# Ramps of hat batches on VectorE, with seven units of four hat batches, in an audio tower on one core

## The chip, the core and the metric

The kernel runs on one core of a Trainium2 chip. Five engines run their own instruction streams and meet through semaphores: TensorE (PE in the profile, with its weight loads as PEld), VectorE (DVE), ScalarE (ACT), GpSimd (POOL) and SyncE (SP, which here only issues DMAs). Each engine takes its instructions in the order in which they were written; one that waits holds up all behind it. The metric is the device time of one execution in microseconds.

## The reference

The input is 128 batches of 750 rows of 64 channels. Each batch is cut into 46 windows of 16 rows. A convolution gives each row of a window an offset `dx` and a weight offset `dy`; each row is then read at a fractional position, between two neighbours:

```python
px = base[None] + dx
x0 = jnp.floor(px)
frac = px - x0
v0 = _gather_cols(xt, x0i, l)
v1 = _gather_cols(xt, x0i + 1, l)
wy = jnp.maximum(0.0, 1.0 - jnp.abs(dy))
val = wy[:, None] * ((1.0 - frac)[:, None] * v0 + frac[:, None] * v1)
out = jnp.einsum('bckw,dck->bwd', val, w_def) + b_def
```

With a class token in front that makes 47 tokens of 128 features a batch. Behind it come a layer norm and attention whose scores have an added term (a small network with a tanh on each pair of tokens), then a second layer norm, eight experts of which each token takes the best two, and a shared expert. Both add to the tokens.

## The kernel before

The 128 batches are worked in 16 units of 8 (`NB`). All is in fp32. Within a unit the eight batches get their `val` rows in two ways.

*By gathers.* GpSimd issues indirect DMAs (L386), 12 for each pair of batches, 128 rows each, into `G`, which has two buffers, one for each parity of the unit. VectorE's `combine` (L644, L645, L649) weights the two neighbours, adds them and turns the sum into `VT`. A unit has up to three such pairs (`GP`), so 36 gathers.

*By hats.* For the other batches the read between neighbours is a product of matrices: a row at position r counts with the hat max(0, 1 - |px - r|). SyncE spreads the positions `px` over all partitions (`PXB`, for the extra batches `PXE`) and loads the rows of x (`XN`, `XNE`). A batch is done in two halves. For each half ScalarE makes three distances |px - r| (L445, 128x736 each) into one of two buffers `HT` and then turns the whole buffer into hats, Relu(1 - d) (L455, 128x2208, called the ramp here). TensorE multiplies rows and hats (`dense`, L853), 48 matmul records a half, into bank 0. VectorE's `dense_out` (L671) multiplies the result by `wy` into `VT`.

Two batches of every unit go by hats. In the units that `FULLER` names, four do, and those have two gathered pairs, 24 gathers, in place of three. I call them fuller units, the others ordinary. `dense_before(u)` counts hat batches before unit u. Then the token matmuls (`b3`, L795) take all of `VT`, and attention and experts follow.

GpSimd does nothing but gathers after its opening memsets. For a pair it waits for the positions (`idx`, made by VectorE in `places`, L584) and for the buffer (`g_free`).

The order of each engine is written by hand. `ORDER` lists the pieces of one step for each engine; `AHEAD` and `SHIFTED` say how many units ahead of the step's number a piece works. On ScalarE `h0` to `h3` and `k0` to `k11` are the distances and ramps in turn; on VectorE `c` is combine, `n` dense_out, `g` the weighting of an expert, `a4` the positions; on TensorE `n0` to `n7` are the halves of the hat batches; on SyncE `y0` loads XN (and XNE), `q0` spreads positions.

Of the kernel before, what the change touches and what calls it, by code (L numbers as in the profile page):

```python
# [51 lines left out]
FIRST = ("near", "place")  # L52


AHEAD = {"m": 0, "e": 0, "r": -1, "f": -2, "g": -2, "d": -2, "c": 1, "b": 1, "n": 1, "h": 2, "k": 1, "a": 3, "p": 3,
         "q": 3, "y": 3, "x": 4, "w": -1}
SHIFTED = {
    "tensor": {"n0": 2, "m0": 1},
    "vector": {"n0": 2, "g0": -1, "n1": 2, "m1": 1, "r7": 0, "g1": -1, "r8": 0, "m2": 1, "g2": -1, "m3": 1, "g3": -1, "m4": 1, "r10": 0, "g4": -1, "r11": 0, "n2": 2, "r12": 0, "r6": 0, "c0": 2, "c1": 2, "c2": 2, "r13": 0},
# [3 lines left out]
ORDER = {  # L63
    "tensor": ("fs m1 r7 n1 f0 r8 ds d8 m2 r9 f1 m3 n2 r10 m4 f2 n3 d0 m5 m51 f3 n4 m52 d1 r11 n5 f4 "
               "d2 f5 r12 d3 n6 n7 f6 b3 d4 f7 a3 d5 a4 d6 d7 m0 n0").split(),
    "scalar": ("k0 fs r7 k1 f0 k2 r9 f1 m3 k3 k4 m41 m4 k5 f2 k6 m5 m51 k7 k8 f3 k9 m52 f4 k10 k11 f5 h0 r12 "
               "h1 h2 f6 h3 f7 a3 r6 a4 m0").split(),
    "vector": ("n3 g5 r14 b3 g6 r6 g7 a4 d8 r7 c0 m1 r8 n0 m2 g0 c1 m3 g1 m4 r10 g2 c2 n1 g3 n2 r11 g4 r12 r13").split(),
    "sync": ("y0 w0 p0 q0 x0 e0 e1 e2 d9").split(),
}  # L70

ORDERS = {
    -3: {**ORDER, "sync": ("y0 x0 p0 q0").split()},
    -2: {**ORDER, "scalar": ("a3 a4 h0 h1 h2 h3").split(), "sync": ("x0 y0 p0 q0").split()},
}


# [19 lines left out]
def audio_tower(nc, x, turned, consts, pw, est, shares, out):  # L97
# [4 lines left out]
    with ctx:  # L102
# [164 lines left out]
        @block.sync  # L267
        def _(sp):
            def load_x(m, h):

                u = 2 * m + h
                if u == 0:
                    return
                sp.wait_ge(off_full, u)
                sp.dma_start(XT[:, :, :], turned[u]).then_inc(x_in, 16)

            def write_positions(m, h):

                u = 2 * m + h
                sp.wait_ge(pw_ready, u + 1)  # L280
                for r, t in ((1, rowx), (0, roww)):
                    q = 32 * (1 - r) + 8
                    first = 0 if u in FULLER else 1
                    dst = pw[u, r].rearrange("e (t c) -> t e c", t=K)
                    sp.dma_start(dst[:, first:2, :], t[q:q + K, first:2, :]).then_inc(pw_out, 16)

            def spread_positions(m, h):

                u = 2 * m + h
                sp.wait_ge(pw_out, 2 * 16 * (u + 1))  # L290
# [4 lines left out]
                if u in FULLER:
                    v = fuller_before(u)
                    if v:
                        sp.wait_ge(dense_read, dense_before(FULLER[v - 1] + 1))
                    sp.dma_start(PXE[:, :], pw[bass.ds(u, 1), 1, 0].broadcast_to([128, NG * WP * 8])).then_inc(pxx_in, 16)
                    wy = pw[bass.ds(u, 1), 0, 0].rearrange("a (g n) -> g a n", g=NG)  # L300
                    for g in range(NG):
                        sp.dma_start(WYE[32 * g:32 * g + 32, :], wy[g].broadcast_to([32, WP * 8])).then_inc(wyx_in, 16)

            def load_rows(m, h):

                u = 2 * m + h
                if not (isinstance(m, int) and m == 0):
                    sp.wait_ge(dense_read, dense_before(u - 1))
                sp.dma_start(XN[h][:, :, :], x[bass.ds(NB * u + GB, 2), :].rearrange(
                    "b (p n) -> p b n", p=128)).then_inc(xn_in[h], 16)  # L310
                if u in FULLER:
                    v = fuller_before(u)
                    if v:
                        sp.wait_ge(dense_read, dense_before(FULLER[v - 1] + 1))
                    sp.dma_start(XNE[:, :, :], x[NB * u + GB - 2:NB * u + GB, :].rearrange(
                        "b (p n) -> p b n", p=128)).then_inc(xnx_in, 16)

            def spread_shares(m, h):

                u = 2 * m + h  # L320
                sp.wait_ge(c_ready, u + 1)
                for j in range(RN):
                    sp.dma_start(shares[u, :, RT * j:RT * j + RT], cwT[h][32 * j:32 * j + E, 0:RT]).then_inc(share_out, 16)
                sp.wait_ge(share_out, 16 * RN * (u + 1))
                for i in range(2):
                    wait(sp, ge_ready, 8 * (u - 1) + 4 * i + 4)
                    src = shares[u:u + 1, 4 * i:4 * i + 4].rearrange("a e n -> a (e n)")
                    sp.dma_start(CB[:, 4 * i:4 * i + 4, :].rearrange("p e n -> p (e n)"),
                                 src.broadcast_to([128, 4 * COLS])).then_inc(share_in[i], 16)

            def write_estimate(a):
                def piece(m, h):
                    u = 2 * m + h
                    sp.wait_ge(est_ready, 2 * u + a + 1)
                    dst = est[bass.ds(u, 1), a].rearrange("u g p k -> p (u g) k")
                    sp.dma_start(dst, EST[0:128:4, a, :].rearrange("p (g k) -> p g k", k=S)).then_inc(est_out, 16)
                return piece

            def read_estimate(m, h):
                u = 2 * m + h  # L340
                src = est[bass.ds(u, 1)].rearrange("u a g (j b) k -> (u a g j) (b k)", j=4)
                sp.wait_ge(est_out, 2 * 16 * (u + 1))
                sp.dma_start(SC[:, :, 0:S], src[0:S, 0:COLS].rearrange("q (b k) -> q b k", k=S)).then_inc(est_in, 16)

            def store(m, h):
                u = 2 * m + h
                sp.wait_ge(h2_ready, u + 1)
                sp.dma_start(out[u], OUTS[h][:, :]).then_inc(out_done[h], 16)

            sp.dma_start(XT[:, :, 0:RCOLS], turned[0, :, :, 0:RCOLS]).then_inc(x_first, 16)  # L350
            sp.dma_start(XT[:, :, RCOLS:XCOLS], turned[0, :, :, RCOLS:XCOLS]).then_inc(x_in, 16)
            pieces = {"x0": load_x, "w0": spread_shares, "p0": write_positions, "q0": spread_positions, "y0": load_rows, "d9": store,
                      "e0": write_estimate(0), "e1": write_estimate(1), "e2": read_estimate}
# [41 lines left out]
        def _(act):  # L395
# [36 lines left out]
            def hats(b, half):  # L432
# [13 lines left out]
                                       src.rearrange("p (g n w i) -> p i g n w", g=NG, n=4, i=2)[:, bb, :, :, 0:W],  # L446
                                       ACT.Abs, bias=cs["lneg"][:, 3 * half + c:3 * half + c + 1]).then_inc(abs_ready, 1)

                def values(m, h):
                    u = 2 * m + h  # L450
                    if b >= 2 and u not in FULLER:
                        return
                    act.wait_ge(abs_ready, 3 * (2 * (dense_before(u) + b) + half + 1))
                    rows_ = HT[half][:, :, :, :].rearrange("p c g n -> p (c g n)")
                    act.activation(rows_, rows_, ACT.Relu, bias=1.0, scale=-1.0).then_inc(hat_ready, 1)  # L455

                return distances, values
# [61 lines left out]
            def hidden(e):  # L519
                def piece(m, h):  # L520
# [10 lines left out]
            pieces = {"m0": squares(0), "m3": m3, "m41": value_rows, "m4": m4, "m5": m5, "m51": estimates(0), "m52": estimates(1),  # L531
                      "r6": m6, "r7": m7, "r9": squares(1), "r12": m12,
                      "fs": shared_hidden, "a3": offsets_out, "a4": row_hats}
            pieces.update({f"{'hkkk'[b]}{4 * max(b - 1, 0) + 2 * half + i}": hats(b, half)[i]
                           for b in range(4) for half in range(2) for i in range(2)})
            pieces.update({f"f{e}": hidden(e) for e in range(E)})
            first_offsets_out()
            steps("scalar", pieces, -3, -2)
# [12 lines left out]
        def _(dve):  # L551
# [77 lines left out]
            def combine(bp):  # L629
# [20 lines left out]
                                  VAL[:, :, :].rearrange("p (t n) (c i) -> p t (n c) i", t=WG, i=32)).then_inc(vt_ready, 1)  # L650
                return piece

            def dense_out(b):
                def piece(m, h):
                    u = 2 * m + h
# [12 lines left out]
                    wait(dve, tok_full, u)  # L668
                    wy = src.rearrange("p (n w i) -> p i n w", n=4, i=2)[:, b % 2, :, 0:W]
                    for c in range(2):  # L670
                        ins = dve.tensor_tensor(dst[:, c], got[:, c], wy, ALU.mult)  # L671
                    ins.then_inc(dense_read, 1)
                    if b == 3:
                        dve.wait_ge(dense_read, dense_before(u + 1))
# [413 lines left out]
```

## Time and profile before

| | us |
|---|---|
| median of 3 runs | 785.95 (784.53 to 786.19) |
| profiled execution, its own time | 781.12 |
| its span, first to last instruction | 779.3 |

| engine | busy us | share of the span |
|---|---|---|
| TensorE | 689.1 | 88% |
| ScalarE | 612.6 | 79% |
| VectorE | 514.7 | 66% |
| GpSimd | 514.3 | 66% |

Busy time leaves out waits and the issue of DMAs. Matmuls are pipelined, so TensorE's share is not a share of its peak. In the rows further on, a number in brackets behind an instruction is the idle time of its engine just before it, and what ended it.

### The profile page before, as it was taken

What the parts mean: (1) busy time and instruction counts of PE and PEld (TensorE: products, weight loads), DVE (VectorE), ACT (ScalarE), POOL (GpSimd) and SP (SyncE); (2) the same over time, 40 slices, a digit from 0 to 9 for tenths busy, and PEclk for the clock granted to TensorE, in tenths of its full rate; (3) what the DMA queues carried; (4) which work ended last, traced back from release to release, by engine and by line L of the source; (5) the groups of instructions that cost most, each with busy time, mean ns of one, the idle gap of its engine ahead of it and who ended that gap; (6) DMA issues with size and microseconds to landing.
All of it is one profiled execution on the core that took longest, in us unless ns stands there. A gap on an engine that the chain in (4) does not pass through costs nothing.

```text
span 779.3 us, 18068 instructions
## 1 busy us (share of the span) xinstructions
PE 689.1 (88%) x7000; PEld 416.7 (53%) x7000; DVE 514.7 (66%) x1304; ACT 612.6 (79%) x1064; POOL 514.3 (66%) x540
## 2 busy tenths in 40 slices
PE   3447887889988999999989999999979999999897
PEld 1234544454744747464655647474745656565454
DVE  3321948666653879797844879797926979686653
ACT  2798788777988979797998888897999797973542
POOL 4777777777777777777775777777776777730000
PEclk9999989898999999999999999999999999999989
DMA  7942536563624546484724555585626453412022
GB/s 241 316 164 77 184 84 186 181 233 111 232 56 156 197 120 233 115 308 100 259 55 156 188 140 213 149 276 141 216 57 192 157 174 99 146 33 93 24 86 99
DMA packets 55735, 121.63 MB, mean 156 GB/s; under 512 B 27361, under 2 KB 38369, under 8 KB 53473
## 3 DMA queue, kind: packets, MB, share of 16 engines
q1 hardware_dynamic: 38464, 85.50, 31.3%
q0 software_dynamic: 16896, 34.64, 17.1%
q8 instruction: 55, 0.90, 0.5%
q10 hardware_dynamic: 288, 0.34, 0.1%
q14 instruction: 32, 0.25, 0.1%
HBM read 115.75 MB, written 4.67 MB: 155 GB/s over the span
## 4 chain that ended last, share of the span: by engine, by line
PE 56%; ACT 18%; POOL 12%; issue 6%; DMA 4%; DVE 3%; SPq 0%; DVEq 0%; POOLq 0%; ACTq 0%
POOL G L386 12%; PE bank L853 11%; PE bank L965 9%; PE bank L977 8%; PE bank L795 8%; ACT HT L445 8%; ACT HT L455 6%; PE bank L813 3%; PE bank L881 2%; DMA XT<-in_turned 2%; PE bank L869 2%; PE bank L889 2%; PE bank L930 2%; PE bank L822 1%; PE bank L947 1%
## 5 line engine op out<-in xcount | busy, mean ns | idle before, releaser
L386 POOL DMA_INDIRECT G<-in_x,idx x528 | 512.3, 970 | 176.2 <-issue 157.9
L445 ACT ACTIVATE HT<-PXB,c_near 128x736 f32<-128x736 f32 x192 | 173.2, 969 | 1.8 <-PE bank L853 1.5
L455 ACT ACTIVATE HT<-HT 128x2208 f32<-128x2208 f32 x80 | 163.3, 2041 | 0.9
L853 PE MATMUL bank<-HT,XN 128*32 128x184 f32 x3072 | 138.0, 329 | 15.1 <-ACT HT L455 14.4
L853 PEld LDWEIGHTS bank<-HT,XN 128*32 128x32 f32 x3072 | 96.1, 112 | 60.9 <-issue 34.2
L965 PE MATMUL bank<-Z,c_experts 128*128 128x376 f32 x288 | 122.9, 510 | 0.0
L524 ACT ACTIVATE HE<-bank,c_mats 128x376 f32<-128x376 f32 x128 | 73.0, 570 | 54.3 <-PE bank L965 53.9
L977 PE MATMUL bank<-GE,c_experts 128*128 128x376 f32 x256 | 106.9, 509 | 6.7 <-DVE GE L760 6.7
L760 DVE TENSOR_TENSOR GE<-HE,CB 128x376 f32<-128x376 f32 x128 | 69.3, 544 | 56.1 <-ACT HE L524 46.1
L644 DVE TENSOR_TENSOR G<-G,bank 128x1536 f32<-128x1536 f32 x44 | 76.9, 1748 | 24.4 <-DMA G<-in_x,idx 23.9
L795 PE MATMUL bank<-VT,c_mats 128*128 128x380 f32 x256 | 87.0, 494 | 1.4 <-DVEq L676 1.3
L965 PEld LDWEIGHTS bank<-Z,c_experts 128*128 128x128 f32 x288 | 50.6, 194 | 37.5 <-issue 16.3
L977 PEld LDWEIGHTS bank<-GE,c_experts 128*128 128x128 f32 x256 | 43.6, 190 | 48.8 <-DVE GE L760 17.0
L795 PEld LDWEIGHTS bank<-VT,c_mats 128*128 128x128 f32 x256 | 49.6, 195 | 36.8 <-issue 4.3
L853 PE MATMUL bank<-HT,XNE 128*32 128x184 f32 x768 | 38.0, 353 | 17.1 <-ACT HT L455 15.6
L498 ACT ACTIVATE SC<-SC,smx 47x47 f32<-47x47 f32 x128 | 40.7, 324 | 5.1 <-DVE smx L709 5.1
L649 DVE STREAM_TRANSPOSE VT<-VAL 128x768 f32<-128x768 f32 x44 | 43.1, 978 | 1.5
L445 ACT ACTIVATE HT<-PXE,c_near 128x736 f32<-128x736 f32 x48 | 43.9, 989 | 0.0
L645 DVE TENSOR_TENSOR VAL<-G 128x768 f32<-128x768 f32 x44 | 42.2, 959 | 1.5
L853 PEld LDWEIGHTS bank<-HT,XNE 128*32 128x32 f32 x768 | 26.4, 120 | 30.7 <-ACT HT L455 14.9
L697 DVE TENSOR_TENSOR TH<-hq,bank 128x1128 f32<-128x1128 f32 (+1 forms) x32 | 41.5, 1302 | 0.5
L475 ACT ACTIVATE TH<-TH 128x1128 f32<-128x1128 f32 (+1 forms) x32 | 35.6, 1120 | 7.2 <-DVE TH L697 7.1
(128 smaller groups left out, 836.8 us busy)
## 6 DMA issues: line engine op xcount, KB each, us to landing
CB<-shares SPq DMA_DIRECT2D x32, 752.0 KB
XT<-in_turned SPq DMA_DIRECT2D x15, 1536.0 KB
PXB<-pw SPq DMA_DIRECT2D x16, 768.0 KB, 4.8
G<-in_x,idx POOLq DMA_INDIRECT x528
XN<-in_x SPq DMA_DIRECT2D x16, 384.0 KB, 3.5
WYB<-pw SPq DMA_DIRECT2D x64, 48.0 KB
PXE<-pw SPq DMA_DIRECT2D x4, 768.0 KB
out<-OUTS SPq DMA_DIRECT2D x16, 188.0 KB, 6.9
```

The costliest lines, as they stand in the source:

```text
L386: pool.indirect_dma_start(out=G[h][:, col, :], out_offset=None, in_=x.rearrange("b (l c) -> (b l) c", c=C), in_offset=bass.IndirectOffsetO ...
L445: act.activation(HT[half][:, c, :, :].rearrange("p g (n w) -> p g n w", n=4), src.rearrange("p (g n w i) -> p i g n w", g=NG, n=4, i=2)[:, ...
L455: act.activation(rows_, rows_, ACT.Relu, bias=1.0, scale=-1.0).then_inc(hat_ready, 1)
L524: act.activation(HE[e % 4][:, :], cols(up_bank(u, e + 1)), ACT.Relu, bias=cs["fb1"][:, e:e + 1]).then_inc(he_ready, 1)
L644: chain(dve.tensor_tensor(pairs, pairs, awp[:, k0:k0 + n, :].unsqueeze(3).broadcast_to([128, n, 2, C]), ALU.mult))
L645: dve.tensor_tensor(VAL[:, :, :], pairs[:, :, 0, :], pairs[:, :, 1, :], ALU.add).then_inc(g_free, 1)
L649: dve.transpose(VT[:, :, 96 * bp:96 * bp + 96].rearrange("p q (t i) -> p t q i", i=32), VAL[:, :, :].rearrange("p (t n) (c i) -> p t (n c) ...
L760: dve.tensor_tensor(GE[e % 4][:, :], HE[e % 4][:, :], CB[:, e, :], ALU.mult).then_inc(ge_ready, 1)
L795: mm = pe.matmul(bank[0][:, 0:TOK], wdef[:, q, :], VT[:, q, :], start=(q == 0), stop=(q == KP - 1))
L853: mm = pe.matmul(bank[0][32 * g:32 * g + 32, HW * c:HW * c + HW], rows_[:, bb, C * ch + 32 * c:C * ch + 32 * c + 32], HT[half][:, k, g, :] ...
L965: pe.matmul(cols(up_bank(u, k)), w1e[:, e, :], Z2[h][:, :], start=True, stop=True).then_inc(up_full, 1)
L977: pe.matmul(cols(4), w2e[:, e, :], HS[:, 0:COLS] if e == E else GE[e % 4][:, :], start=(e == E), stop=(e == E - 1)).then_inc(down_done, 1)
```

## The change

`FULLER` has seven units in place of four: 0, 2, 4, 6, 8, 10 and 12. There are 46 hat batches in place of 40, and 41 gathered pairs (492 gathers) in place of 44 (528).

ScalarE makes only the distances. The ramp of every half moves to VectorE (`ramps`, pieces `j0` to `j7`), as min(d - 1, 0) in one instruction of one source, in place in `HT`. That is the hat with its sign turned, so `dense_out` multiplies by -1 as well, with scalar_tensor_tensor.

The loads for the extra batches (XNE, PXE, four of WYE) become a piece of their own, `z0`, on SyncE behind `x0`, two units ahead; they were parts of `y0` and `q0`, three ahead. The tables are written anew for these pieces.

```diff
-FULLER = (0, 4, 8, 12)
+FULLER = (0, 2, 4, 6, 8, 10, 12)
...
-    "sync": ("y0 w0 p0 q0 x0 e0 e1 e2 d9").split(),
+    "sync": ("y0 w0 p0 q0 x0 z0 e0 e1 e2 d9").split(),
...
+            def load_extra(m, h):
+
+                u = 2 * m + h
+                if u not in FULLER:
+                    return
+                sp.wait_ge(pw_out, 2 * 16 * (u + 1))
+                if fuller_before(u):
+                    sp.wait_ge(dense_read, dense_before(FULLER[fuller_before(u) - 1] + 1))
+                sp.dma_start(XNE[:, :, :], x[NB * u + GB - 2:NB * u + GB, :].rearrange(
+                    "b (p n) -> p b n", p=128)).then_inc(xnx_in, 16)
+                sp.dma_start(PXE[:, :], pw[bass.ds(u, 1), 1, 0].broadcast_to([128, NG * WP * 8])).then_inc(pxx_in, 16)
+                wy = pw[bass.ds(u, 1), 0, 0].rearrange("a (g n) -> g a n", g=NG)
+                for g in range(NG):
+                    sp.dma_start(WYE[32 * g:32 * g + 32, :], wy[g].broadcast_to([32, WP * 8])).then_inc(wyx_in, 16)
...
-                def values(m, h):
-                    u = 2 * m + h
-                    if b >= 2 and u not in FULLER:
-                        return
-                    act.wait_ge(abs_ready, 3 * (2 * (dense_before(u) + b) + half + 1))
-                    rows_ = HT[half][:, :, :, :].rearrange("p c g n -> p (c g n)")
-                    act.activation(rows_, rows_, ACT.Relu, bias=1.0, scale=-1.0).then_inc(hat_ready, 1)
...
+            def ramps(b, half):
+                def piece(m, h):
+                    u = 2 * m + h
+                    if b >= 2 and u not in FULLER:
+                        return
+                    dve.wait_ge(abs_ready, 3 * (2 * (dense_before(u) + b) + half + 1))
+                    rows_ = HT[half][:, :, :, :].rearrange("p c g n -> p (c g n)")
+                    dve.tensor_scalar(rows_, rows_, 1.0, 0.0, ALU.subtract, ALU.min).then_inc(hat_ready, 1)
+                return piece
...
-                        ins = dve.tensor_tensor(dst[:, c], got[:, c], wy, ALU.mult)
+                        ins = dve.scalar_tensor_tensor(dst[:, c], got[:, c], -1.0, wy, ALU.mult, ALU.mult)
```

GpSimd, the first seven units, before. A row is one unit's gathers; the digit behind G is the buffer:

```order
L386 DMA G0<-in_x,idx0 128x128 x24
L386 DMA G1<-in_x,idx1 128x128 x36
L386 DMA G0<-in_x,idx0 128x128 x36
L386 DMA G1<-in_x,idx1 128x128 x36
L386 DMA G0<-in_x,idx0 128x128 x24
L386 DMA G1<-in_x,idx1 128x128 x36
L386 DMA G0<-in_x,idx0 128x128 x36
```

The same place after:

```order
L387 DMA G0<-in_x,idx0 128x128 x24
L387 DMA G1<-in_x,idx1 128x128 x36
L387 DMA G0<-in_x,idx0 128x128 x24
L387 DMA G1<-in_x,idx1 128x128 x36
L387 DMA G0<-in_x,idx0 128x128 x24
L387 DMA G1<-in_x,idx1 128x128 x36
L387 DMA G0<-in_x,idx0 128x128 x24
```

Every even unit up to the twelfth has 24 gathers now; units 13, 14 and 15 keep 36.

VectorE, in an ordinary step, before, from the attention's residual (h1) to the second combine:

```order
L719 TENSOR_TENSOR h11<-bank5,h01 128x376
L671 TENSOR_TENSOR VT<-bank0,WYB1 128x4x46 x2
L625 TENSOR_TENSOR Z<-SQHC,bank7 128x8x47
L760 TENSOR_TENSOR GE0<-HE0,CB 128x376
L644 TENSOR_TENSOR G1<-G1,bank1 128x1536
L645 TENSOR_TENSOR VAL<-G1 128x768
L649 STREAM_TRANSPOSE VT<-VAL 128x3x8x32
```

After:

```order
L721 TENSOR_TENSOR h11<-bank5,h01 128x376
L652 TENSOR_SCALAR HT0<-HT0 128x2208
L673 SCALAR_TENSOR_TENSOR VT<-bank0,WYB1 128x4x46 x2
L617 TENSOR_TENSOR Z<-SQHC,bank7 128x8x47
L762 TENSOR_TENSOR GE0<-HE0,CB 128x376
L652 TENSOR_SCALAR HT1<-HT1 128x2208
L636 TENSOR_TENSOR G1<-G1,bank1 128x1536
L637 TENSOR_TENSOR VAL<-G1 128x768
L641 STREAM_TRANSPOSE VT<-VAL 128x3x8x32
```

Two ramps stand among the read-out, the layer norm, an expert and the combine. There are four in an ordinary unit and eight in a fuller one.

ScalarE, near the end of a step, before. HE is an expert's hidden layer, eg the gate:

```order
L445 ACTIVATE HT0<-PXB0,c_near 128x736 x3
L511 ACTIVATE eg<-lg 128x24
L455 ACTIVATE HT0<-HT0 128x2208
L445 ACTIVATE HT1<-PXB0,c_near 128x736 x3
L524 ACTIVATE HE2<-bank3,c_mats 128x376
L455 ACTIVATE HT1<-HT1 128x2208
L524 ACTIVATE HE3<-bank2,c_mats 128x376
```

After:

```order
L446 ACTIVATE HT0<-PXB0,c_near 128x736 x3
L504 ACTIVATE eg<-lg 128x24
L446 ACTIVATE HT1<-PXB0,c_near 128x736 x3
L517 ACTIVATE HE2<-bank3,c_mats 128x376
L517 ACTIVATE HE3<-bank2,c_mats 128x376
```

The two ramps are gone and the distances stand closer.

## Rows read from the trace of the kernel before

**Rows 1.** The page's busy times by engine, and GpSimd's busy tenths in 40 slices.

```profile
PE 689.1 (88%) x7000; PEld 416.7 (53%) x7000; DVE 514.7 (66%) x1304; ACT 612.6 (79%) x1064; POOL 514.3 (66%) x540
POOL 4777777777777777777775777777776777730000
```

**Rows 2.** Waits of GpSimd: us in total, times, longest us.

```profile
POOL G L386 <- issue: 157.9, 518, 0.3
POOL G L386 <- DVE idx L584: 18.3, 10, 7.7
```

**Rows 3.** The costliest groups: count, busy us, mean ns of one, idle before.

```profile
L386 POOL DMA_INDIRECT G<-in_x,idx x528 | 512.3, 970 | 176.2 <-issue 157.9
...
L455 ACT ACTIVATE HT<-HT 128x2208 f32<-128x2208 f32 x80 | 163.3, 2041 | 0.9
...
L760 DVE TENSOR_TENSOR GE<-HE,CB 128x376 f32<-128x376 f32 x128 | 69.3, 544 | 56.1 <-ACT HE L524 46.1
L644 DVE TENSOR_TENSOR G<-G,bank 128x1536 f32<-128x1536 f32 x44 | 76.9, 1748 | 24.4 <-DMA G<-in_x,idx 23.9
...
L649 DVE STREAM_TRANSPOSE VT<-VAL 128x768 f32<-128x768 f32 x44 | 43.1, 978 | 1.5
...
L645 DVE TENSOR_TENSOR VAL<-G 128x768 f32<-128x768 f32 x44 | 42.2, 959 | 1.5
```

**Rows 4.** GpSimd's timeline: start us, us, idle before; its first gathers and its last.

```profile
10.30 1.09 POOL L386 DMA_INDIRECT G<-in_x,idx  x1 [7.71 <-DVE idx L584]
...
14.18 0.94 POOL L386 DMA_INDIRECT G<-in_x,idx  x1 [0.30 <-issue]
...
689.45 1.56 POOL L386 DMA_INDIRECT G<-in_x,idx  x1 [0.30 <-issue]
```

**Rows 5.** Busy us by engine in an ordinary and a fuller unit's stretch.

```profile
327.40:367.20 39.80, 38.94 (x393) 23.75 (x396) 32.54 (x80) 33.31 (x63) 30.35 (x32) 1.00 0.63 205
367.20:421.70 54.50, 49.32 (x585) 30.25 (x588) 30.51 (x83) 53.15 (x80) 41.40 (x44) 0.97 0.49 150
```

**Rows 6.** The chain: start us, us; token matmuls of units 0 and 15, one half.

```profile
68.21 5.36 PE bank L795 x16
...
253.77 2.01 PE bank L853 x48
...
704.25 5.12 PE bank L795 x16
```

**Rows 7.** VectorE's groups by form: read-outs, and small one-source operations.

```profile
L767 DVE SCALAR_TENSOR_TENSOR OUTS<-bank,c_mats,h 128x376 f32<-128x376 f32 x16 | 9.7, 609 | 6.0 <-PE bank L977 5.6
...
L606 DVE TENSOR_SCALAR ry<-ishift 94x4 int32<-94x4 int32 x32 | 5.3, 166 | 1.1
...
L671 DVE TENSOR_TENSOR VT<-bank,WYE 128x184 f32<-128x184 f32 x16 | 4.9, 344 | 31.8 <-PE bank L853 31.7
...
L780 DVE TENSOR_SCALAR least<-c_mats 128x64 f32<-128x64 f32 x1 | 0.2, 196 | 0.0
```

**Rows 8.** Timeline, gathers with the VectorE operations that met them, three places.

```profile
292.22 0.94 POOL L386 DMA_INDIRECT G<-in_x,idx  x1 [0.30 <-issue]
...
292.69 0.18 DVE L582 TENSOR_SCALAR rr<-px 128x36 f32<-128x36 f32 x1
...
336.90 0.96 DVE L645 TENSOR_TENSOR VAL<-G 128x768 f32<-128x768 f32 x1
337.44 1.23 POOL L386 DMA_INDIRECT G<-in_x,idx  x1 [0.31 <-issue]
...
465.13 0.95 POOL L386 DMA_INDIRECT G<-in_x,idx  x1 [0.30 <-issue]
...
465.65 0.43 DVE L582 TENSOR_SCALAR rr<-px 128x36 f32<-128x36 f32 x1
```

**Rows 9.** SyncE's timeline: the load of XT and the next issue.

```profile
432.79 0.42 SPq L275 DMA_DIRECT2D XT<-in_turned  x1
...
448.12 2.03 SPq L336 DMA_DIRECT2D est<-SQHC  x2
```

More of the change, by code:

```diff
@@ L52 @@
 FIRST = ("near", "place")
-AHEAD = {"m": 0, "e": 0, "r": -1, "f": -2, "g": -2, "d": -2, "c": 1, "b": 1, "n": 1, "h": 2, "k": 1, "a": 3, "p": 3,
-         "q": 3, "y": 3, "x": 4, "w": -1}
+AHEAD = {"m": 0, "e": 0, "r": -1, "f": -2, "g": -2, "d": -2, "c": 1, "b": 1, "n": 1, "h": 2, "k": 1, "j": 2, "a": 3, "p": 3,
+         "q": 3, "y": 3, "z": 2, "x": 4, "w": -1}
 SHIFTED = {
@@ L65 @@
                "d2 f5 r12 d3 n6 n7 f6 b3 d4 f7 a3 d5 a4 d6 d7 m0 n0").split(),
-    "scalar": ("k0 fs r7 k1 f0 k2 r9 f1 m3 k3 k4 m41 m4 k5 f2 k6 m5 m51 k7 k8 f3 k9 m52 f4 k10 k11 f5 h0 r12 "
-               "h1 h2 f6 h3 f7 a3 r6 a4 m0").split(),
-    "vector": ("n3 g5 r14 b3 g6 r6 g7 a4 d8 r7 c0 m1 r8 n0 m2 g0 c1 m3 g1 m4 r10 g2 c2 n1 g3 n2 r11 g4 r12 r13").split(),
-    "sync": ("y0 w0 p0 q0 x0 e0 e1 e2 d9").split(),
+    "scalar": ("k2 fs r7 f0 k3 r9 f1 m3 k4 m41 m4 f2 k5 m5 m51 k6 f3 m52 f4 k7 f5 h0 r12 "
+               "h1 f6 f7 a3 r6 a4 m0").split(),
+    "vector": ("n3 g5 r14 b3 g6 j0 r6 g7 j1 a4 d8 r7 c0 m1 r8 j2 n0 m2 g0 j3 c1 m3 g1 m4 j4 r10 g2 n1 j5 c2 g3 j6 n2 r11 j7 g4 r12 r13").split(),
+    "sync": ("y0 w0 p0 q0 x0 z0 e0 e1 e2 d9").split(),
 }
@@ L73 @@
     -3: {**ORDER, "sync": ("y0 x0 p0 q0").split()},
-    -2: {**ORDER, "scalar": ("a3 a4 h0 h1 h2 h3").split(), "sync": ("x0 y0 p0 q0").split()},
+    -2: {**ORDER, "vector": ("a4 j0 j1 c0 j2 n0 j3 c1 j4 n1 j5 c2 j6 n2 j7").split(), "scalar": ("a3 a4 h0 h1").split(), "sync": ("z0 x0 y0 p0 q0").split()},
 }
@@ L294, in spread_positions @@
                     sp.dma_start(WYB[h][32 * g:32 * g + 32, :], wy[g].broadcast_to([32, WP * 8])).then_inc(wy_in[h], 16)
[L295 to L302, printed above, removed]
             def load_rows(m, h):
@@ L310, in load_rows @@
                     "b (p n) -> p b n", p=128)).then_inc(xn_in[h], 16)
[L311 to L316, printed above, removed]
+            def load_extra(m, h):
[11 more added lines that the diff above has]
+                    sp.dma_start(WYE[32 * g:32 * g + 32, :], wy[g].broadcast_to([32, WP * 8])).then_inc(wyx_in, 16)
             def spread_shares(m, h):
@@ L351, in _ @@
             sp.dma_start(XT[:, :, RCOLS:XCOLS], turned[0, :, :, RCOLS:XCOLS]).then_inc(x_in, 16)
-            pieces = {"x0": load_x, "w0": spread_shares, "p0": write_positions, "q0": spread_positions, "y0": load_rows, "d9": store,
+            pieces = {"x0": load_x, "w0": spread_shares, "p0": write_positions, "q0": spread_positions, "y0": load_rows, "z0": load_extra, "d9": store,
                       "e0": write_estimate(0), "e1": write_estimate(1), "e2": read_estimate}
@@ L447, in distances @@
                                        ACT.Abs, bias=cs["lneg"][:, 3 * half + c:3 * half + c + 1]).then_inc(abs_ready, 1)
-                def values(m, h):
-                    u = 2 * m + h
-                    if b >= 2 and u not in FULLER:
-                        return
-                    act.wait_ge(abs_ready, 3 * (2 * (dense_before(u) + b) + half + 1))
-                    rows_ = HT[half][:, :, :, :].rearrange("p c g n -> p (c g n)")
-                    act.activation(rows_, rows_, ACT.Relu, bias=1.0, scale=-1.0).then_inc(hat_ready, 1)
-                return distances, values
+                return distances
             def squares(ln):
@@ L533, in _ @@
                       "fs": shared_hidden, "a3": offsets_out, "a4": row_hats}
-            pieces.update({f"{'hkkk'[b]}{4 * max(b - 1, 0) + 2 * half + i}": hats(b, half)[i]
-                           for b in range(4) for half in range(2) for i in range(2)})
+            pieces.update({f"{'hkkk'[b]}{2 * b + half}": hats(b, half) for b in range(4) for half in range(2)})
             pieces.update({f"f{e}": hidden(e) for e in range(E)})
@@ L772, in _ @@
             pieces.update({f"n{b}": dense_out(b) for b in range(4)})
+            pieces.update({f"j{2 * b + half}": ramps(b, half) for b in range(4) for half in range(2)})
             pieces.update({f"g{e}": weighted(e) for e in range(E)})
```

## The prediction

> **What bounds the kernel now.** I read the page's busy shares first, then who GpSimd waits for, then GpSimd's own timeline at both ends, then busy time by stretch, and last the chain. Busy shares alone name TensorE (88%) and leave GpSimd at 66% [rows 1]. The waits correct that: 518 of the 528 gathers stand only behind an issue gap, 157.9 us in all, 0.305 each, and GpSimd waited for positions (`idx`) ten times, 18.3 us with 7.7 of them at the very start [rows 2]. So a gather costs 0.970 + 0.305 = 1.275 us of GpSimd's queue [rows 2, 3], and 528 of them make 673 us. The first starts at 10.3 us and the last ends at 689.45 + 1.56 = 691.0 [rows 4], 680.7 us later: GpSimd has about 7.8 us of real idleness in the whole run. Its tenths read 7 in nearly every slice because the gap isn't counted as busy.
>
> TensorE is as tight in an ordinary unit: 38.94 us busy of 39.80, VectorE 32.54, ScalarE 33.31. In a fuller unit (one with four batches by hats) the stretch is 54.5 us and ScalarE is busy for 53.15 of it, TensorE for 49.32 [rows 5]. So the kernel rests on three things: ScalarE in fuller units, TensorE in ordinary ones, GpSimd all along. At the end GpSimd is on time to the microsecond: its last gather ends at 691.0, and the token matmuls of unit 15 start at 704.2 [rows 4, 6]. From the last gather to the end of the span are 779.3 - 691.0 = 88.3 us, from the token matmuls 75.
>
> **The change part by part.**
>
> *ScalarE's ramps go.* 80 ramps of 2.04 us leave it, 163 us [rows 3]. An ordinary unit falls to 33.3 - 4 x 2.04 = 25.2 us, a fuller one to 53.2 - 8 x 2.04 = 36.8 [rows 3, 5]. ScalarE then sets no pace; fuller units are TensorE's.
>
> *Three more fuller units.* TensorE gets 6 more batches of two halves; a half takes 2.01 us in line [rows 6]. A fuller unit on TensorE alone is 38.9 + 4 x 2.01 = 46.9 us, an ordinary one 38.9. Unit 0's token matmuls start at 68.2 [rows 6]; with six fuller and nine ordinary units after it, TensorE alone would bring unit 15's to 68.2 + 6 x 46.9 + 9 x 38.9 = 699.7, against 704.2 now, and the span to 774.7. That is all that a freed ScalarE can give: 4.6 us, since three more fuller units eat the rest. GpSimd gets 36 fewer gathers, 46 us at 1.275. VectorE loses three combines of 1.75 + 0.96 + 0.98 = 3.7 us each and gains twelve read-outs of a third of a us [rows 3, 7], a small gain. The read-outs change to a form with a scalar; the nearest rows of the two forms, 609 and 544 ns, put 0.065 us on each of 92, 6 us in all, beside the waits of VectorE [rows 3, 7].
>
> *VectorE's ramps come.* 46 batches x 2 halves = 92 instructions of one source, 128x2208 in fp32, SBUF to SBUF. No row has this size. The rows of small one-source operations grow from 166 ns at 4 elements to 196 at 64, 0.5 ns an element, while two-input operations grow from 544 ns at 376 to 959 at 768, 1.06 ns an element [rows 3, 7]. So one-source operations run at two elements at a time, and a ramp takes 0.166 + 2204 x 0.5 to 0.53 ns = 1.27 to 1.33 us; I take 1.30. At the other end, one element at a time, it would be 2.50. VectorE gets 92 x 1.30 = 120 us, 5.2 in an ordinary unit (32.5 to 37.7) and 10.4 in a fuller one (30.5 to 40.9) [rows 5]: under TensorE's figures, but with little room for waits in ordinary units.
>
> *What the ramps do to the gathers.* Here the trace has small pieces of what the ramps will do at length. A one-source VectorE operation that starts 0.52 us into a gather takes 0.43 us in place of 0.18 and ends 0.95 us after the gather's start; one that starts 0.47 us in takes its 0.18 [rows 8]. So from about 0.5 to 0.77 us of each gather GpSimd holds something that a one-source operation needs. The other way round, a two-input operation that covers a gather's start stretches it: the sum into VAL ends at 337.86, and the gather that began at 337.44 ends 0.81 us after that, 1.23 us in place of 0.94 [rows 8]; the last gather has 1.56 [rows 4]. So a gather needs the port near its start, with 0.13 us to spare (0.94 - 0.81), and again at 0.5. A ramp of 1.30 us is longer than a whole gather with its gap, 0.94 + 0.30 = 1.24 us [rows 4], so every ramp covers a need. From a random point the next need is on average (0.5 x 0.5 + 0.75 x 0.75) / (2 x 1.25) = 0.325 us off; the hold is 1.30 - 0.325 - 0.13 = 0.85 us, and 92 of them are 78 us. The bounds are 0 (the second need can be put off, and the first seldom meets a ramp) and 1.17, a need at once less the 0.13 to spare: 0 to 108 us. I take 0.85, the mean over the points.
>
> The Trainium skill (SBUF — State Buffer, section "SBUF: two separate sides") says that VectorE and GpSimd share a port pair as an exclusive lock for a whole instruction, and that a DMA issued by GpSimd under a two-port VectorE operation ended about 115 ns after that operation. Read as 0.115 us added rather than 0.13 spared, it gives 1.09 us a ramp, 100 us, and a time of 841. The row with 0.81 us in place of 0.94 speaks for the smaller figure, and the sum stays with it.
>
> *SyncE.* The three loads of the extra batches (six DMAs) move behind the load of XT, a step later, in more units. Ahead of the estimate's writes SP is idle from 433.2 to 448.1 [rows 9], which hides the issues. If they land late, ScalarE waits, with some 10 us to spare in such a unit: nothing on the path.
>
> *The sum.* GpSimd, never idle but for the same 7.8 us: 10.3 + 492 x 1.275 (627.3) + 78 + 7.8 = 723.4 for its last gather, 32 later than now. With 36 x 1.275 + 4 x 0.85 = 49 us of gathers in each of units 13 to 15 against 39 of TensorE, nothing catches this up. Behind it the same 88.3 us: a span of 811.7. The profiled execution took 781.12 with a span of 779.3, 1.8 more, so 813.5. The median of the runs shown is 785.95, 1.0062 times the profiled one: **818 us**, 4% slower.
>
> **The rivals.**
>
> *Faster: gathers aren't held.* For it: the operation that ran from 0.47 to 0.65 us into a gather crossed the second need, and the gather took its 0.94 all the same [rows 8]; its writes may be put off freely. Then TensorE sets the pace: 774.7 + 1.8 = 776.5, times 1.0062, 781. It decides where GpSimd's last gather, 13.2 us ahead of the token matmuls, ends by 686.5, so at a hold under (686.5 - 10.3 - 627.3 - 7.8) / 92 = 0.45 us a ramp. Against it: a ramp lasts seven times as long as that operation, and covers the next gather's start too, where holds are seen.
>
> *VectorE becomes the bound.* Its 7.3 us of idle time in an ordinary unit are latencies behind TensorE and ScalarE. If half of them stay, an ordinary unit takes 37.7 + 3.7 = 41.4, unit 15's token matmuls start at 68.2 + 6 x 46.9 + 9 x 41.4 = 722, and the span is 797: 804 us. It decides the time only at a hold under about 0.7; above it, it adds to GpSimd's a little.
>
> *One element at a time.* Then a ramp takes 2.50 us, VectorE has 42.5 us in an ordinary unit and 50.5 in a fuller one, 3.6 over TensorE each: 15 x 3.6 = 54 over 774.7, 829, and up to 888 with all of today's idle time kept; 836 to 895 us. The 196 ns at 64 elements speak against it.
>
> *The change does not do what it says:* ramps that wait in VectorE's queue for distances would leave TensorE without hats. The queue has other work between each pair, and ScalarE runs early now; I give it nothing of its own.
>
> **How the numbers follow.** Gathers held, 0.68, 805 to 849 (the top is 108 us in place of 78). VectorE's pace, 0.14, 795 to 812. TensorE's pace, 0.12, 778 to 790. One element at a time, 0.06. The range leaves out the last and most of TensorE's pace, and begins at 784. Faster by over 0.2% (about what a measurement of this kernel can tell from no change) 0.10, within 0.2% 0.05, slower 0.85.
>
> **What would show it.** Ramps at 1.3 us. Many gathers at 1.5 to 2.2 us wherever a ramp runs, GpSimd's busy time at 492 x 0.970 + 78 = 555 us, and its last gather near 723. ScalarE at some 25 and 37 us busy in the two kinds of unit. VectorE waiting for G in units 13 to 15, and the chain running through GpSimd at the end. Wrong would be gathers that stay at 0.95 us beside ramps (781 to 804), or ramps at 2.5 us.

## The result and the profile after

The changed kernel takes 839.47 us (median of 10 runs, 833.77 to 842.84) against 783.41 (10 runs, 781.59 to 786.19): a ratio of 1.070, 95% interval 1.067 to 1.073. It is slower, inside the range that was given (784 to 849), but by 7.0% where 818 against 785.95 meant 4.1%. The profiled execution has a span of 835.3 us against the 811.7 of the sum.

The page after: busy us by engine, GpSimd's tenths in 40 slices, and the groups that answer to [rows 1, 3].

```profile
PE 723.6 (87%) x7576; PEld 434.2 (52%) x7576; DVE 614.5 (74%) x1399; ACT 493.4 (59%) x1020; POOL 558.5 (67%) x504
POOL 5777777787777758766577747787577777760000
...
L387 POOL DMA_INDIRECT G<-in_x,idx x492 | 556.5, 1131 | 189.7 <-issue 147.4
...
L652 DVE TENSOR_SCALAR HT<-HT 128x2208 f32<-128x2208 f32 x92 | 120.5, 1311 | 39.2 <-ACT HT L446 39.2
```

A ramp takes 1.311 us, where 1.30 was taken. The gathers are busy for 556.5 us; 492 undisturbed ones of 0.944 (the median of both traces) would be 464.4, so 92.1 us are stretch. Before it was 512.3 - 528 x 0.944 = 13.9, or 13.0 for 492. The ramps hold GpSimd for 79.1 us, 0.86 each; the sum had 78.

What the sum did not have shows in the waits, which answer to [rows 2]. Waits of GpSimd after: us in total, times, longest.

```profile
POOL G L387 <- issue: 147.4, 483, 0.4
POOL G L387 <- DVE idx L576: 42.4, 9, 8.0
```

Less the first wait (7.3) and the ordinary gap of 0.3 in the others, GpSimd stands idle for 32.7 us until VectorE has the next positions, where the sum kept 7.8. Its first and last gathers, as in [rows 4]:

```profile
9.88 1.09 POOL L387 DMA_INDIRECT G<-in_x,idx  x1 [7.29 <-DVE idx L576]
...
747.85 0.94 POOL L387 DMA_INDIRECT G<-in_x,idx  x1 [0.30 <-issue]
```

The last one ends at 748.8 in place of 723.4. Of the 25 us between, all is idle time: 9.9 + 492 x (0.944 + 0.305) + 92.1 + 32.7 = 749. Behind it come 86.5 us (88.3 before). The chain that ended last does go through GpSimd at the end, as forecast: from 585 to 770 us gathers are 64% of it. But VectorE, which was to wait for gathers in units 13 to 15, does so once, for 1.00 us, in unit 15:

```profile
750.40 1.75 DVE L636 TENSOR_TENSOR G<-G,bank 128x1536 f32<-128x1536 f32 x1 [1.00 <-DMA G<-in_x,idx]
```

In the middle of the run GpSimd waits for the steps, and they do not wait for it. The same two kinds of stretch as in [rows 5], from one unit's token matmuls to the next: length, busy us of PE, PEld, DVE, ACT, POOL, then the granted clock, DMA share, GB/s.

```profile
443.80:484.80 41.00, 39.41 (x389) 23.69 (x390) 36.02 (x83) 25.90 (x59) 31.29 (x28) 1.00 0.49 158
484.80:538.80 54.00, 50.28 (x582) 30.12 (x580) 39.84 (x91) 36.48 (x72) 36.70 (x32) 0.94 0.49 160
```

ScalarE is down to 25.9 and 36.5 us, as worked out, and yet an ordinary step takes 41.0 us in place of 39.8 and a fuller one 54.0, as long as when ScalarE set it. The forecast had 38.9 and 46.9 for TensorE alone. In the ordinary step VectorE is busy for 36.0 of 41.0. It waits for another engine for 3.6 us only, 3.3 of them behind the token matmuls that open the step; the rest is short gaps between its own instructions:

```profile
DVE h L687 <- PE bank L798: 3.3, 1, 3.3
```

The chain of that stretch (449 to 484) runs through it:

```profile
450.39 1.22 DVE HT L652
...
457.74 1.76 DVE G L636
459.50 0.03 issue
459.53 0.97 DVE VAL L637
460.52 0.98 DVE VT L641
...
464.33 1.22 DVE HT L652
...
482.61 0.47 DVE Z L615
```

TensorE waits at the end of it, 1.6 us for Z. In the fuller step the chain goes through something else, the positions of the extra batches:

```profile
503.46 10.94 DMA PXE<-pw
514.40 0.02 issue
514.43 0.03 ACT HT L446
```

SyncE issues PXE behind the positions, XT and XNE, and it lands 10.9 us later. ScalarE, in its own timeline, stands still for it:

```profile
508.77 0.49 ACT L473 ACTIVATE Y<-bank 128x376 f32<-128x376 f32 x1 [0.72 <-PE bank L913]
514.43 2.71 ACT L446 ACTIVATE HT<-PXE,c_near 128x736 f32<-128x736 f32 x3 [5.17 <-DMA PXE<-pw]
```

Behind that wait in ScalarE's queue stand the tanh of the attention and an expert, and behind those VectorE and TensorE. TensorE waits twice, 1.89 and 1.37 us, its granted clock falls (0.50 from 522.0 to 526.1), and one half runs at the lower of its two levels, 3.91 us in place of 2.08:

```profile
518.70 0.69 PE L933 MATMUL bank<-TH,c_mats 128*32 128x282 f32 x8 [1.89 <-ACT TH L468]
519.32 1.39 PE L968 MATMUL bank<-Z,c_experts 128*128 128x376 f32 x2
522.09 3.91 PE L856 MATMUL bank<-HT,XNE 128*32 128x184 f32 x48 [1.37 <-DVE VT L673]
```

So there are three candidates: A, the late load; B, GpSimd's holds; C, VectorE's queue. Runs 1 to 4 were planned for A and B; C became a theory with run 3, and runs 5 to 11 followed.

### The profile page after: what moved, and what is told of

The parts are those of the page before. It is cut to its first block, busy times and chain, and to the rows that moved or that the text cites. A ratio compares the mean times of both kernels' runs of the same rounds, so it can differ in the third digit from the quotient of the medians.

```text
span 835.3 us, 19277 instructions
## 1 busy us (share of the span) xinstructions
PE 723.6 (87%) x7576; PEld 434.2 (52%) x7576; DVE 614.5 (74%) x1399; ACT 493.4 (59%) x1020; POOL 558.5 (67%) x504
## 4 chain that ended last, share of the span: by engine, by line
PE 32%; POOL 22%; DVE 19%; issue 11%; DMA 10%; ACT 4%; SPq 2%; POOLq 0%; DVEq 0%; ACTq 0%
POOL G L387 22%; PE bank L798 8%; PE bank L856 7%; PE bank L980 4%; PE bank L968 4%; DMA PXE<-pw 4%; DVE HT L652 4%; ACT HT L446 2%; DVE G L636 2%; DVE GE L762 2%; DMA XT<-in_turned 2%; DMA G<-in_x,idx 2%; PE bank L816 1%; DVE VAL L637 1%; DVE VT L673 1%
## 5 line engine op out<-in xcount | busy, mean ns | idle before, releaser
L387 POOL DMA_INDIRECT G<-in_x,idx x492 | 556.5, 1131 | 189.7 <-issue 147.4
L652 DVE TENSOR_SCALAR HT<-HT 128x2208 f32<-128x2208 f32 x92 | 120.5, 1311 | 39.2 <-ACT HT L446 39.2
L446 ACT ACTIVATE HT<-PXE,c_near 128x736 f32<-128x736 f32 x84 | 75.3, 965 | 66.2 <-PE bank L856 36.8
L856 PE MATMUL bank<-HT,XNE 128*32 128x184 f32 x1344 | 68.2, 360 | 22.3 <-DVE VT L673 21.0
L636 DVE TENSOR_TENSOR G<-G,bank 128x1536 f32<-128x1536 f32 x41 | 71.6, 1747 | 19.7 <-DMA G<-in_x,idx 19.1
L856 PEld LDWEIGHTS bank<-HT,XNE 128*32 128x32 f32 x1344 | 45.1, 123 | 50.0 <-DVE VT L673 27.7
L687 DVE TENSOR_TENSOR h<-bank,pe_b 128x92 f32<-128x92 f32 x48 | 9.2, 247 | 55.2 <-PE bank L798 55.2
L491 ACT ACTIVATE SC<-SC,smx 47x47 f32<-47x47 f32 x128 | 40.9, 320 | 8.3 <-DVE smx L711 8.2
L641 DVE STREAM_TRANSPOSE VT<-VAL 128x768 f32<-128x768 f32 x41 | 40.1, 978 | 1.4
```

What stands on the lines that cost most here:

```text
L387: pool.indirect_dma_start(out=G[h][:, col, :], out_offset=None, in_=x.rearrange("b (l c) -> (b l) c", c=C), in_offset=bass.IndirectOffsetO ...
L446: act.activation(HT[half][:, c, :, :].rearrange("p g (n w) -> p g n w", n=4), src.rearrange("p (g n w i) -> p i g n w", g=NG, n=4, i=2)[:, ...
L491: ins = act.activation(SC[:, b, 0:S], SC[:, b, 0:S], ACT.Exp, bias=smx[:, b:b + 1], accum_out=ssum[:, b:b + 1])
L636: chain(dve.tensor_tensor(pairs, pairs, awp[:, k0:k0 + n, :].unsqueeze(3).broadcast_to([128, n, 2, C]), ALU.mult))
L652: dve.tensor_scalar(rows_, rows_, 1.0, 0.0, ALU.subtract, ALU.min).then_inc(hat_ready, 1)
L856: mm = pe.matmul(bank[0][32 * g:32 * g + 32, HW * c:HW * c + HW], rows_[:, bb, C * ch + 32 * c:C * ch + 32 * c + 32], HT[half][:, k, g, :] ...
```

## The experiments

**1. The loads early.** SyncE is idle between the shares (`w0`) and the positions (`p0`); the loads go there.

```diff
-    "sync": ("y0 w0 p0 q0 x0 z0 e0 e1 e2 d9").split(),
+    "sync": ("y0 w0 z0 p0 q0 x0 e0 e1 e2 d9").split(),
```

> The changed kernel with one edit: SyncE issues the loads of the extra batches (z0) two places earlier in its step, before the positions of the next unit, where it stands idle for some 3 us. Theory A, the late load: a fuller step of the changed kernel takes 54.2 us and holds a wait of 5.2 us of ScalarE for PXE; with the load early it falls to 47 to 50, and GpSimd, whose gathers are held 79 us by the ramps, sets the pace instead: its last gather near 725 in place of 749, a time of 812 to 822. Theory B, GpSimd alone sets the pace already: no change beyond 5 us, 833 to 842.

822.95 us, ratio 1.055 (1.049 to 1.061) in place of 1.070. ScalarE's waits for PXE are gone (29.4 us before), TensorE's granted clock is back at 1.00 in the two steps shown, and fuller steps fall to 50.2 to 52.2:

```profile
431.33:472.59 41.26, 39.46 (x389) 23.67 (x389) 36.27 (x83) 26.16 (x59) 32.62 (x29) 1.00 0.50 160
472.59:522.83 50.24, 48.13 (x581) 29.34 (x579) 39.62 (x91) 36.45 (x71) 36.57 (x32) 1.00 0.56 170
```

The late load cost some 15 us of the span (835.3 to 820.1). A holds, B alone does not; the time lies 1 us above A's range, as the fuller steps lie above its 47 to 50. Both kinds of step stay over TensorE's 38.9 and 46.9. GpSimd still waits for positions, and its last gather ends at 732.1, a little over the 725 expected.

**2. Fewer gathers.** From the second use of a buffer on, every second gather is left out: 282 of the 492 stay. The rows left out keep what they held, so the output is not the kernel's.

```diff
+        def gather_step(u, bp):
+
+            earlier = [v for v in range(u % 2, u, 2) if not (bp == GP - 1 and v in FULLER)]
+            return 2 if earlier else 1
...
+                from_first = gather_step
...
-                    for k in range(4 * WG):
+                    for k in range(0, 4 * WG, from_first(u, bp)):
```

> The changed kernel with every second gather left out (from the second use of each buffer on; the rows left out keep stale data), so that GpSimd has about 270 gathers and can't bind. Theory A, the late load: ordinary steps stay at 41 us, fuller steps at 54, and the time falls by 5 to 15 us only, at the ends, to 822 to 834. Theory B, GpSimd sets the pace: 790 to 805, what VectorE or TensorE leave.

831.82 us, ratio 1.064 (1.058 to 1.071): 4.6 us of span less (835.3 to 830.7). Ordinary steps are 40.9 and fuller ones 54.5; the one step before unit 15's token matmuls falls from 42.2 to 39.4. This is Theory A: with its load late the changed kernel barely depends on GpSimd, though 22% of the chain that ended last went through its gathers.

**3. Both.**

> Both edits: the loads early and every second gather left out. Theory A, the late load and GpSimd one behind the other: 780 to 795, near TensorE's 781, much less than with either edit alone. If VectorE is the bound behind them, 800 to 810.

810.21 us, ratio 1.037 (1.030 to 1.043), span 807.6. With the load early GpSimd is worth 12.5 us (820.1 to 807.6). Neither expectation was the whole: the ordinary steps stay at 40.9 and the fuller ones at 50 to 52 (the first at 48.7) while GpSimd waits 281.8 us for positions, close to the figure put down for VectorE as the bound behind. This is what made C a theory.

**4. Seven units with the ramps on ScalarE.** The kernel before with the change's `FULLER`, its `z0` and SyncE's order, and nothing else.

```diff
-FULLER = (0, 4, 8, 12)
+FULLER = (0, 2, 4, 6, 8, 10, 12)
...
-    "sync": ("y0 w0 p0 q0 x0 e0 e1 e2 d9").split(),
+    "sync": ("y0 w0 p0 q0 x0 z0 e0 e1 e2 d9").split(),
...
```

> Seven fuller units with the ramps on ScalarE as before, the loads where the changed kernel has them: the change without its move of the ramps. If ScalarE's 53 us set a fuller step again and the loads come late on top: fuller steps of 54 to 58 us, ordinary ones of 39.8, 828 to 850. GpSimd has 36 fewer gathers and no holds: its stretched time stays near 13 us in place of 92, and it waits for positions. If the holds are what costs, this kernel is faster than the changed one by 20 us or more; if the seven units cost, it is the same or slower.

835.52 us, ratio 1.069 (1.063 to 1.074), the same as the changed kernel. Its fuller steps take 55 to 59 us, with 23.9 us of ScalarE's waits for PXE in five of them; its ordinary ones 39.0. GpSimd's stretch is 9 us and it idles 111. So the holds are gone, and the time is not: in this arrangement the move of the ramps is worth nothing either way.

**5. Half of each ramp**, with the loads early.

```diff
+                    rows_ = rows_[:, 0:CH // 4 * NG * HW + NG * HW // 2]
                     dve.tensor_scalar(rows_, rows_, 1.0, 0.0, ALU.subtract, ALU.min).then_inc(hat_ready, 1)
```

> The loads early as in the run before, and each ramp over half its columns only (128x1104; the rest keeps its distances). A ramp should take 0.17 + 1100 x 0.52 ns = 0.74 us in place of 1.31. Theory C, VectorE's queue sets the pace where the late loads don't: ordinary steps fall from 41.3 to 39 to 39.5, fuller ones from 50.3 to 47 to 48.5, a time of 780 to 795. The hold of a gather per ramp should fall to 0.74 - 0.325 - 0.13 = 0.28 us, so that GpSimd's stretched time is 13 + 26, near 40 us in place of 94. If TensorE waits for something else, steps stay near 41 and 50 and the time at 812 to 822.

779.27 us, ratio 0.994 (0.991 to 0.997); span 777.4 against 820.1 with whole ramps. TensorE alone was worked out at 774.7. The steps are where Theory C had put them:

```profile
408.77:448.31 39.54, 39.04 (x388) 23.83 (x389) 34.19 (x83) 25.22 (x58) 30.90 (x29) 1.00 0.54 170
448.31:496.21 47.90, 47.24 (x581) 29.37 (x579) 35.28 (x91) 37.12 (x72) 32.26 (x33) 1.00 0.57 179
```

The page's groups for the ramp and the gathers:

```profile
L653 DVE TENSOR_SCALAR HT<-HT 128x1104 f32<-128x1104 f32 x92 | 67.5, 734 | 34.3 <-ACT HT L446 34.1
...
L387 POOL DMA_INDIRECT G<-in_x,idx x492 | 509.0, 1034 | 180.6 <-issue 146.6 <-DVE idx L576 34.0
```

1104 columns take 0.734 us and 2208 take 1.311, 0.52 ns each, half the 1.06 of two-input operations: two elements at a time, as read from small operations. The stretch is 509.0 - 464.4 = 44.6 us, near the 40 expected. Half the ramp frees 53 us of VectorE and 49 of GpSimd together, so this run alone can't part B from C; with run 3, which freed GpSimd alone, it can: 12.5 us were GpSimd's, and the further 30 (807.6 to 777.4) come from the shorter ramps on VectorE. A shorter ramp both frees the queue and hands a half's hats on sooner. In ordinary steps, where VectorE hardly waits, the queue is the cause; in fuller ones the run does not part the two.

**6. The same time on VectorE in a form with two inputs**, with the loads early.

```diff
-                    dve.tensor_scalar(rows_, rows_, 1.0, 0.0, ALU.subtract, ALU.min).then_inc(hat_ready, 1)
+                    n = CH // 4 * NG * HW + NG * HW // 2
+                    dve.tensor_tensor(rows_[:, 0:n], rows_[:, 0:n], rows_[:, n:2 * n], ALU.min).then_inc(hat_ready, 1)
```

> The loads early, and in place of each ramp a minimum of the two halves of the buffer, 128x1104 from two inputs, at one element at a time about as long as a ramp, 1.30 us (not a hat, so what is computed differs). Only its form differs from a ramp. By the reading of the rows before, a two-input operation holds a gather at its start only: 1.30 - 0.62 - 0.13 = 0.55 us each, a stretched time near 64 us in place of 94. Theory C, VectorE's queue: the time stays within 6 us of 823. Theory B, GpSimd's holds set the time: it falls by 20 to 30 us, to 793 to 803.

816.88 us, ratio 1.043 (1.041 to 1.045). The operation takes 1.301 us, the steps stay (41.3 and 50 to 52), the span is 815.2.

```profile
L387 POOL DMA_INDIRECT G<-in_x,idx x492 | 550.8, 1120 | 174.2 <-issue 148.9 <-DVE idx L576 25.3
```

550.8 - 464.4 = 86.4 us of stretch, where 64 was expected. The time is 6 us under run 1's, at the edge of what C allowed and far from B's 20 to 30. The hold is larger than expected. The reading that a two-input operation holds a gather at its start only stands, as the last section shows; what was too small is how often a start is caught. A run in which ramps of full length hold no gather at all was not tried.

**7. Four units with the ramps on VectorE.**

```diff
-FULLER = (0, 2, 4, 6, 8, 10, 12)
+FULLER = (0, 4, 8, 12)
```

> The four fuller units of the kernel before, with the ramps on VectorE: the change without its three units. GpSimd has all 528 gathers and 80 ramps that hold them: 10 + 673 + 80 x 0.86 + 8 = 760 us for its last gather, and a time of 840 to 852 if it sets the end (theory B). If VectorE's queue and the late loads alone set the steps (41 us ordinary, 54 fuller): 68 + 3 x 54 + 12 x 41 + 76 = 798, a time near 800.

849.2 us, ratio 1.085 (1.083 to 1.087). Waits of GpSimd, and its last gather:

```profile
POOL G L387 <- issue: 160.3, 526, 0.3
POOL G L387 <- DVE idx L576: 8.2, 2, 7.9
```

```profile
756.83 0.94 POOL L387 DMA_INDIRECT G<-in_x,idx  x1 [0.30 <-issue]
```

Here GpSimd is never idle after its first gather and ends at 757.8; 760 was worked out by the prediction's sum with the measured hold of 0.86. Two small misses cancel in it: the ramps hold 0.93 each (586.7 us busy), 6 us more, and the 8 us of idle time did not come.

**8. The same with fewer gathers.** Runs 2 and 7 together: 300 of the 528 gathers stay.

> Four fuller units, the ramps on VectorE, and every second gather left out from the second use of each buffer on (stale rows stay). With all gathers GpSimd was never idle and its last one ended at 757.8 us of a span of 844.7. If GpSimd's holds set that (theory B, for four units), the steps fall to VectorE's 41 and the late load's 54: 68 + 3 x 54 + 12 x 41 + 76 = 798, a time of 795 to 808. If not, it stays above 835.

790.62 us, ratio 1.008 (1.005 to 1.011), somewhat under the range expected; ordinary steps 40.8, fuller ones 54.0 to 54.6. Taking work from GpSimd alone takes 56 us from the span (844.7 to 788.7). At four units GpSimd's queue sets the time, and the late load and VectorE's pace show only behind it; at seven it is the smallest of three.

**9. The ramps on ScalarE, seven units, the loads early.** Run 4 with the edit of run 1.

> Seven fuller units, the ramps on ScalarE, the loads early: the partner of the changed kernel with its loads early (823). Ordinary steps 39, fuller ones 53 to 55 by ScalarE's 53 us: 69 + 6 x 54 + 9 x 39.2 + 76 = 822, a time of 812 to 826. Then moving the ramps to VectorE gains nothing, loads early or late. If ScalarE's load was hidden by the late loads alone, 790 to 805.

807.53 us, ratio 1.031 (1.026 to 1.035). ScalarE is busy for 52.68 us of a fuller step of 53.10, and an ordinary one takes TensorE's 38.97:

```profile
428.36:467.33 38.97, 38.97 (x388) 23.84 (x389) 31.34 (x79) 30.54 (x60) 23.07 (x25) 1.00 0.51 161
467.33:520.43 53.10, 47.82 (x581) 29.24 (x580) 30.48 (x83) 52.68 (x81) 33.30 (x35) 1.00 0.53 163
```

It is a little better than the 812 to 826 expected, and better than the ramps on VectorE with the same loads (1.055): the move costs 2.4 points once the load is out of the way. It wins one to four us in a fuller step and loses two in an ordinary one, and the holds come on top.

**10 and 11. A mixture**, with the loads early: VectorE ramps the last three hat batches of fuller units only (42 ramps), ScalarE the rest; then the same with six fuller units (0, 2, 4, 6, 8, 12).

```diff
+        def on_vector(u, b):
+
+            return b >= 1 and u in FULLER
...
```

> A mixture: seven fuller units, the loads early, and only the ramps of the last three hat batches of fuller units on VectorE (42), the others (50) on ScalarE. VectorE has 32.5 us in an ordinary unit, ScalarE 33.3; in a fuller one VectorE 38.4 and ScalarE 40.9. GpSimd's last gather: 10 + 627 + 42 x 0.86 + 8 = 681. If VectorE's queue was the cause, ordinary steps take 39.5 and fuller ones 47 to 50, a time of 775 to 795, near the kernel before. If fuller steps stay at 50 to 54 by the order of the pieces, 795 to 815.

> The mixture with six fuller units (0, 2, 4, 6, 8, 12): one fuller step of 51 becomes an ordinary one of 39, GpSimd gets 12 more gathers and 6 ramps less. Steps: 64 + 5 x 51 + 10 x 39 + 76.5 = 786, a time of 784 to 792 against 800 for seven; GpSimd: 10 + 642 + 36 x 0.86 + 8 = 691, no bound if its idle time on positions shrinks to that. If GpSimd's waits for positions stay at 37 us, 800 to 808.

800.27 us, ratio 1.022 (1.020 to 1.025), and 787.05, ratio 1.004 (1.002 to 1.006). Ordinary steps take 39.0 in both, TensorE's own time, near the 39.5 put down for C. Fuller ones stay at 50.5 to 52.4, the figure put down for the order of the pieces, with TensorE waiting 18.8 us in all (of the first) for read-outs into VT. So taking two of a fuller unit's eight ramps from VectorE gains nothing there, while halving all eight gave 47.9: VectorE's amount of work alone does not set a fuller step, and which wait in its order does stays open. GpSimd's last gather ends at 706.5 and 699.9, later than the 681 and 691 worked out. Neither beats the kernel before, so no version that was run does, other than the one with half ramps (by 0.6%), which leaves work out.

## Why the prediction came out as it did

*What ramps do to GpSimd's queue* was right: 79.1 us of holds against 78, ramps of 1.311 us against 1.30, and a tail of 86.5 against 88.3. The row in which two-input operations stretch a gather [rows 8], and the row in which 64 elements cost 30 ns more than 4 [rows 7], carried these. Where GpSimd is never idle (run 7), taking gathers away is worth 56 us.

*That this queue sets the time* was wrong for most of the change. In the changed kernel taking gathers away is worth 4.6 us of span (run 2), and 12.5 with the loads early (run 3), of some 56 in all. The time still fell into the band given for held gathers, 805 to 849, and that is partly luck: the late load and VectorE's order make 832 when 210 of the 492 gathers are left out.

*The time was short by 23.6 us of span* (811.7 against 835.3), and 25 us of it is one term: "never idle but for the same 7.8 us". It measured 32.7. The sum let GpSimd run against TensorE's steps. A fuller and an ordinary unit ask 60 x 1.275 + 12 x 0.86 = 86.8 us of GpSimd, TensorE's pair was 46.9 + 38.9 = 85.8, so GpSimd would have been the longer by one. The pair took 95.0, and GpSimd's waits from the middle of the run on are up to 8.0 us. With the loads early a pair takes 91.5, and GpSimd waits 4.3 to 5.0 in three of the middle pairs. The longer steps follow from two steps of the part on the change.

*"ScalarE waits, with some 10 us to spare in such a unit: nothing on the path"* (SyncE) failed. The loads were indeed issued in SP's idle time, but PXE landed 10.9 us after its issue, behind PXB, XT and XNE, and what ScalarE lost was not its own spare time: the tanh behind the waiting distances is on TensorE's way. With the load early the span falls by 15.2 us. Spare time of an engine over a whole step says nothing of one wait in the middle of its queue.

*"Under TensorE's figures, but with little room for waits in ordinary units"* (VectorE's ramps) was the other. 36.0 us of VectorE's work in a step is under 38.9, but with the 3.6 us in which it waits and the gaps between its instructions the step became 41.0. The rival of VectorE as the bound named this with 41.4, and was held to matter only if GpSimd's hold were small. It mattered beside it: later steps mean later positions, and GpSimd idles. The fuller step, TensorE's 46.9 in the sum, measured 54.0: about 4 of the difference are the late load (50.2 without it, run 1), and half the ramps take it on to 47.9 (run 5); what the whole ramps cost there beyond VectorE's time stays open (run 10).

*The rivals.* TensorE's pace (781) is what run 5 reaches, 779, with half the ramp work left out. One element at a time fell with the 1.311 us. That gathers are not held at all fell with the 92.1 us of stretch; an operation too short to matter had spoken for it.

*ScalarE's relief* came out as worked out (25.9 and 36.5 us against 25.2 and 36.8) and bought nothing in the total: run 4 with the ramps left on ScalarE takes the same time as the changed kernel, and with the loads early (run 9) it is the faster one.

The Trainium skill (SBUF — State Buffer, section "SBUF: two separate sides") has the DMA end some 115 ns after the VectorE operation that kept GpSimd out. This trace shows both: a gather that had started freely and met a ramp later ended 0.11 us after it, one whose start was covered 0.81 us after, as in the last section. The rule's 841 came nearer to the measured time than 818, but by a hold of 1.09 us that no mean here shows (0.86).

## What to carry to other kernels

A chain of equally tight engines does not gain from relief of one: work out what each has left after the move, in its order and with its waits, and not only the one that the move frees or the one that it hurts most. An operation that keeps GpSimd from its DMAs cost the gather queue some two thirds of its length here (0.86 of 1.31 us). Whether that costs time, test by taking gathers away: a fifth of the chain that ended last went through them, and with 210 of 492 left out the span fell by 4.6 us. When a load moves behind others in its queue, compare issue to landing with the moment of use in the middle of the step, and ask what else stands behind the engine that will wait.

## What the runs showed of the hardware

A gather has two moments at which VectorE can keep it out, and the price differs. Timeline of the changed kernel, a ramp that begins 0.11 us into a gather, and an expert's product with a ramp right behind it:

```profile
422.53 1.53 POOL L387 DMA_INDIRECT G<-in_x,idx  x1 [0.30 <-issue]
```

```profile
422.64 1.31 DVE L652 TENSOR_SCALAR HT<-HT 128x2208 f32<-128x2208 f32 x1 [2.05 <-ACT HT L446]
```

```profile
412.23 2.34 POOL L387 DMA_INDIRECT G<-in_x,idx  x1 [0.30 <-issue]
```

```profile
412.00 0.54 DVE L762 TENSOR_TENSOR GE<-HE,CB 128x376 f32<-128x376 f32 x1
412.46 1.30 DVE L652 TENSOR_SCALAR HT<-HT 128x2208 f32<-128x2208 f32 x1
```

In the first the ramp ends at 423.95 and the gather at 424.06, 0.11 us later: the gather did all but its last part beside the ramp. In the second the product covers the gather's start, the ramp follows without a break, and the gather gets in behind both: it ends at 414.57, 0.81 us after the ramp. Product and ramp, which follow each other without a break, hold the gather together.

Not every long operation holds one. The combine's first product (L636) takes an input from a bank, 1.75 us each time; it lies over the start of 44 gathers by more than 0.25 us, and none of them ends 0.81 us behind it. The sum behind it (L637), from `G` alone, lies so over 26, and all 26 do.

The second moment showed at the one-source ramp and not at the two-input operation that took its place. In run 6 the two-input operation begins 0.14 us into a gather, and the gather takes its 0.95 all the same:

```profile
40.10 0.95 POOL L387 DMA_INDIRECT G<-in_x,idx  x1 [0.30 <-issue]
```

```profile
40.24 1.31 DVE L653 TENSOR_TENSOR HT<-HT 128x1104 f32<-128x1104 f32 x1 [0.75 <-ACT HT L446]
```

No gather of run 6 ends some 0.12 us behind such an operation; in run 1, with the same loads, 33 gathers end so behind a ramp and 55 end 0.81 us behind one. In run 6 79 end 0.81 us behind the two-input operation, for 26 of them with another operation over the gather's start and this one right behind it. So the form does count for a gather that has begun, and not for one whose start is covered. The two-input form held 0.80 us each, (86.4 - 13.0) / 92, hardly less than the ramps' 0.86, where 0.55 was expected for starts met at random, because VectorE's work comes back to back and covers more of them.
